# Attention over 16 batches: first scores from f16 heads in pairs on row groups, and a pipeline three batches deep

## What was changed

- First scores take only the f16 high parts of queries and keys (contraction over 32 rows instead of 96). Four quarters of the keys and four copies of the queries lie on four groups of 32 partitions; a unit is a pair of matmuls on two row groups into two neighbouring banks, 401 keys each, and one VectorE reduction covers both banks (16 units a batch, where there were 32 bank reductions).
- The copies come by 9 small DMAs a batch, issued from ScalarE's queue. One of them writes the third 32 rows of the key operand, which VectorE copied before.
- Keys and values are made two batches ahead instead of one, in one bank (3), in key tiles 0 and 4; the values are turned in tile 8. Key and value buffers are threefold. The context still has two buffers, and its next load waits for the keys and values of two batches before.
- Second scores use two single banks (0 and 1) instead of two pairs; the exponent is taken per bank, 512 elements wide, twice as many instructions.
- The loops over batches are written out.

```diff
+KB = 401
-ITEMS = 36
-
-V_STEP = 2
+UNITS = 16
+ITEMS = UNITS + 1
+COPIES = 9
+PVB = 2
+UNITS_AT = (2, 2, 1, 2, 1, 2, 1, 2, 1, 2, 0, 0, 0)
+KV_AT, V_AT, TURN_AT = (0, 4), 8, 10
-        ks = [carve(802, F16) for _ in range(2)]
+        ks = [carve(802, F16) for _ in range(3)]
+        km = [carve(202, F16) for _ in range(2)]
+        qm = [carve(512, F16) for _ in range(2)]
         vt = carve(1602)
-        vv = [carve(KT * DH).rearrange("p (k n) -> p k n", k=KT) for _ in range(2)]
+        vv = [carve(KT * DH).rearrange("p (k n) -> p k n", k=KT) for _ in range(3)]
-        mxp = carve(8 * 4).rearrange("p (i k) -> p i k", i=8)
+        mxp = carve(8 * 2).rearrange("p (i k) -> p i k", i=8)
...
-            def item_bank(b, p):
-                wait(pe, s_itemfree, ITEMS * b + p - 2)
-                return bank(5 + p % 3)
-
-            def kv(b, u, p, first):
+            def kv(b, p):
+
                 if p == 0:
-                    pe.wait_ge(s_ctx[u], first)
-                o = item_bank(b, p)
+                    pe.wait_ge(s_ctx[b % 2], 16 * (b // 2 + 1))
+                    wait(pe, s_vv, b)
+                else:
+                    pe.wait_ge(s_klo, 2 * b + 1)
                 for c in range(DC):
                     for r in range(2):
                         k0, n = BLK[2 * p + r]
-                        last = mm(o[64 * r:64 * r + 64, 0:n], wkv[:, c, :], ctx[u][:, c, k0:k0 + n],
+                        last = mm(ps[64 * r:64 * r + 64, 3, 0:n], wkv[:, c, :], ctx[b % 2][:, c, k0:k0 + n],
                                   start=(c == 0), stop=(c == DC - 1))
-                last.then_inc(s_item, 1)
-
-            def v_there(b):
-
-                item_bank(b, 2)
-                wait(pe, s_khi, 4 * (b + 1))
+                last.then_inc(s_kvp, 1)
 
             def v_turn(b):
-                o = bank(7)
+
+                pe.wait_ge(s_klo, 2 * b + 2)
                 for kt in range(KT):
                     nk = min(P, NKEY - kt * P)
-                    last = nc.tensor.transpose(o[0:nk, 32 * kt:32 * kt + 32], vt[96:128, kt * P:kt * P + nk],
+                    last = nc.tensor.transpose(ps[0:nk, 3, 32 * kt:32 * kt + 32], vt[96:128, kt * P:kt * P + nk],
                                                ident[96:128, 96:128])
+                last.then_inc(s_vt, 1)
+
+            def item_bank(b, n):
+
+                wait(pe, s_itemfree, ITEMS * b + n - 1)
+                return 4 + 2 * ((ITEMS * b + n) % 2)
+
+            def s1(b, n):
+
+                o = item_bank(b, n)
+                i, part = divmod(n, 2)
+                if n == 0:
+                    pe.wait_ge(s_copied, 16 * COPIES * (b + 1))
+                for e in range(2):
+                    g = slice(32 * (2 * part + e), 32 * (2 * part + e) + 32)
+                    last = mm(ps[:, o + e, 0:KB], qm[b % 2][g, i * P:(i + 1) * P], km[b % 2][g, 0:KB], start=True, stop=True)
                 last.then_inc(s_item, 1)
 
-            def s1(b, u, i, part):
-
-                for blk in (2 * part, 2 * part + 1):
-                    k0, n = BLK[blk]
-                    o = item_bank(b, 3 + 4 * i + blk)
-                    if i == 0 and blk == 0:
-                        wait(pe, s_itemfree, ITEMS * b + 2)
-                    mm(o[:, 0:n], qs[0:96, bass.ds(b * 1024 + i * P, P)], ks[u][0:96, k0:k0 + n],
-                       start=True, stop=True).then_inc(s_item, 1)
-
             def turn_max(b):
-                o = item_bank(b, 35)
-                wait(pe, s_mx, b + 1)
-                nc.tensor.transpose(o[0:8, 0:P], mx, ident[:, :]).then_inc(s_item, 1)
-
-            def prepare(b, u, kt, first, product):
-
-                if kt < 2:
-                    kv(b, u, kt, first)
-                if V_STEP < kt <= V_STEP + 8:
-                    s1(b, u, kt - V_STEP - 1, 0)
-                product()
-                if V_STEP < kt <= V_STEP + 8:
-                    s1(b, u, kt - V_STEP - 1, 1)
-                if kt == V_STEP + 9:
-                    turn_max(b)
-
-            def s2(b, u, kt):
+                o = item_bank(b, UNITS)
+                pe.wait_ge(s_mx, b + 1)
+                nc.tensor.transpose(ps[0:8, o, 0:P], mx, ident[:, :]).then_inc(s_item, 1)
+
+            def s2(b, kt, q):
+
+                n = 2 * (KT * b + kt) + q
+                nk = min(P, NKEY - kt * P)
+                wait(pe, s_exp, n - 1)
+                if kt == 0 and q == 0:
+                    pe.wait_ge(s_itemfree, ITEMS * (b + 1))
+                mm(ps[0:nk, n % 2, :], ks[b % 3][0:104, kt * P:kt * P + nk],
+                   qs[0:104, b * 1024 + q * 512:b * 1024 + q * 512 + 512], start=True, stop=True).then_inc(s_s2, 1)
+
+            def pv(b, kt):
                 k = KT * b + kt
-                s = (KT * u + kt) % 2
                 nk = min(P, NKEY - kt * P)
-                wait(pe, s_exp, k - 1)
+                pe.wait_ge(s_exp, 2 * k + 2)
                 if kt == 0:
-                    wait(pe, s_itemfree, ITEMS * (b + 1))
-                for q in range(2):
-                    last = mm(ps[0:nk, 2 * s + q, :], ks[u][0:104, kt * P:kt * P + nk],
-                              qs[0:104, bass.ds(b * 1024 + q * 512, 512)], start=True, stop=True)
-                last.then_inc(s_s2, 1)
-
-            def pv(b, u, kt):
-                k = KT * b + kt
-                s = (KT * u + kt) % 2
-                nk = min(P, NKEY - kt * P)
-                wait(pe, s_exp, k + 1)
-                if kt == 0:
+                    pe.wait_ge(s_vv, b + 1)
                     wait(pe, s_pvfree, b)
-
-
-                for k, a in enumerate((vv[u][0:nk, kt, :], ones[0:nk, 0:DH])):
+                for h, a in enumerate((vv[b % 3][0:nk, kt, :], ones[0:nk, 0:DH])):
                     for j in range(4):
-                        last = mm(ps[32 * j:32 * j + 32, 4, 256 * k:256 * k + 256].rearrange("p (c t) -> p c t", c=DC), a,
-                                  pr[s][0:nk, :].rearrange("p (c j t) -> p c j t", c=DC, j=4)[:, :, j, :],
-                                  start=(kt == 0 and k == 0), stop=(kt == KT - 1 and k == 1))
+                        last = mm(ps[32 * j:32 * j + 32, PVB, 256 * h:256 * h + 256].rearrange("p (c t) -> p c t", c=DC), a,
+                                  pr[k % 2][0:nk, :].rearrange("p (c j t) -> p c j t", c=DC, j=4)[:, :, j, :],
+                                  start=(kt == 0 and h == 0), stop=(kt == KT - 1 and h == 1))
                 last.then_inc(s_pv, 1)
 
-            def batch(b, u, nxt):
-                s2(b, u, 0)
+            pe.wait_ge(s_wkv, 16)
+            pe.wait_ge(s_qlo, 8)
+            kv(0, 0)
+            kv(0, 1)
+            v_turn(0)
+            for n in range(UNITS):
+                if n == 8:
+                    kv(1, 0)
+                if n == 12:
+                    kv(1, 1)
+                s1(0, n)
+            turn_max(0)
+            v_turn(1)
+            for q in range(2):
+                s2(0, 0, q)
+            for b in range(B):
+                n = 0
                 for kt in range(KT):
-                    turn = nxt is not None and kt == V_STEP + 1
-                    if turn:
-                        v_there(b + 1)
-                    if kt + 1 < KT:
-                        s2(b, u, kt + 1)
-                    if turn:
-                        v_turn(b + 1)
-                    if nxt is not None:
-                        prepare(b + 1, 1 - u, kt, nxt, lambda: pv(b, u, kt))
-                    else:
-                        pv(b, u, kt)
-
-            pe.wait_ge(s_wkv, 16)
-            wait(pe, s_qlo, 8)
-            for kt in range(KT):
-                if kt == V_STEP + 1:
-                    v_there(0)
-                    v_turn(0)
-                prepare(0, 0, kt, 16, lambda: None)
-            batch(0, 0, 16)
-            batch(1, 1, 32)
-            with pe.Fori(1, B // 2 - 1) as i:
-                batch(2 * i, 0, 16 * (i + 1))
-                batch(2 * i + 1, 1, 16 * (i + 2))
-            batch(B - 2, 0, 16 * (B // 2))
-            batch(B - 1, 1, None)
+                    nb, nkt = (b, kt + 1) if kt + 1 < KT else (b + 1, 0)
+                    if nb < B:
+                        s2(nb, nkt, 0)
+                    if b + 1 < B and n < n_at(kt):
+                        s1(b + 1, n)
+                        n += 1
+                    if nb < B:
+                        s2(nb, nkt, 1)
+                    if b + 2 < B and kt in KV_AT:
+                        kv(b + 2, KV_AT.index(kt))
+                    if b + 2 < B and kt == V_AT:
+                        v_turn(b + 2)
+                    pv(b, kt)
+                    if b + 1 < B and n < n_at(kt):
+                        s1(b + 1, n)
+                        n += 1
+                    if b + 1 < B and kt == TURN_AT:
+                        turn_max(b + 1)
...
-            def kv(b, u, p):
-                if p == 0:
-                    wait(act, s_pv, KT * (b - 1))
```

(231 more changed lines are left out.)

## The program it belongs to

```python
x = x + _L0_xattn_ref(_layernorm(x, axis=-1), ctx_1024, ctx_1024, L0_xattn_w_q, L0_xattn_w_kv, L0_xattn_w_concat)
...
c = jnp.concatenate([mem, kv], axis=1)
qh = (q @ w_q).reshape(B, L, N_HEAD, D_HEAD).transpose(0, 2, 1, 3)
kvp = c @ w_kv
k, v = (kvp[..., :D_HEAD], kvp[..., D_HEAD:])
attn_score = jnp.einsum('bhid,bjd->bhij', qh, k) / np.sqrt(D_HEAD)
attn_prob = jax.nn.softmax(attn_score, axis=-1)
out = jnp.einsum('bhij,bjd->bhid', attn_prob, v)
out = out.transpose(0, 2, 1, 3).reshape(B, L, D)
return out @ w_concat
```

## Where the time went without the edit

| what | value |
|---|---|
| median of three runs | 1593.52 us |
| the profiled execution's own time | 1610.35 us |
| its span | 1608.3 us |
| TensorE busy | 1397.6 us (87%) |
| VectorE busy | 1057.7 us (66%) |
| ScalarE busy | 719.2 us (45%) |
| GpSimd busy | 226.9 us (14%) |
| TensorE's share of the chain that ended last | 76% |
| mean granted TensorE clock | 0.903 of full speed |

### One profiled run, no edit

One profiled execution on the slowest core, in us unless ns is written; L12 is line 12 of the kernel. 1 busy time (PEld: TensorE's weight loads), 2 busy tenths in 40 slices (PEclk: granted clock), 3 DMA queues, 4 the chain that ended last, 5 costly groups with the idle time before them and its releaser, 6 DMA issues.

```text
span 1608.3 us, 28565 instructions
## 1 busy us (share of the span) xinstructions
PE 1397.6 (87%) x11346; PEld 634.4 (39%) x11346; DVE 1057.7 (66%) x2150; ACT 719.2 (45%) x1047; POOL 226.9 (14%) x169
## 2 busy tenths in 40 slices
PE   4589999999999999936849999997888999999778
PEld 2223333333333333322324454543334545555333
DVE  6897777666667766268779496867644868434642
ACT  2524444554444544365534455552346544453220
POOL 5266555544420000000000000000000000000000
PEclk9679999999899999968978898887899989998879
DMA  6178666565632200001101121111122111111101
GB/s 221 72 272 298 240 215 210 186 220 210 226 143 82 108 0 1 1 26 51 55 26 53 54 80 53 53 53 53 53 79 75 58 53 54 70 63 54 54 35 46
DMA packets 40508, 159.11 MB, mean 99 GB/s; under 512 B 5152, under 2 KB 5536, under 8 KB 38368
## 3 DMA queue, kind: packets, MB, share of 16 engines
q1 hardware_dynamic: 40416, 157.83, 27.2%
HBM read 130.54 MB, written 27.26 MB: 98 GB/s over the span
## 4 chain that ended last, share of the span: by engine, by line
PE 76%; DVE 12%; ACT 7%; issue 3%; POOL 1%; DMA 0%; SPq 0%; DVEq 0%; ACTq 0%; POOLq 0%
PE ps L672 22%; PE ps L533 12%; PE ps L490 7%; PE ps L466 6%; PE ps L518 6%; PE ps L709 4%; PE ps L681 4%; PE ps L595 3%; PE ps L802 3%; PE ps L449 2%; PE ps L866 1%; PE ps L578 1%; DVE wst L1316 1%; DVE arena L1195 1%; DVE arena L1294 1%
## 5 line engine op out<-in xcount | busy, mean ns | idle before, releaser
L933 ACT ACTIVATE arena<-ps 128x1024 f32<-128x1024 f32 (+1 forms) x208 | 211.5, 1024 | 250.7 <-PE ps L518 250.0
L1190 DVE TENSOR_REDUCE arena<-ps 128x1 f32<-128x400 f32 (+1 forms) x512 | 259.2, 567 | 37.8 <-PE ps L490 36.9
L672 PE MATMUL ps<-arena,wh 128*128 128x512 f16 x1024 | 262.2, 415 | 10.6 <-ACT arena L1004 10.6
L672 PEld LDWEIGHTS ps<-arena,wh 128*128 128x128 f16 x1024 | 107.2, 106 | 169.0 <-issue 66.9
L533 PE MATMUL ps<-arena 128*32 128x256 f32 (+1 forms) x1664 | 136.3, 399 | 26.0 <-ACT arena L933 24.8
L490 PE MATMUL ps<-arena 96*128 96x400 f16 (+1 forms) x512 | 147.5, 357 | 0.0
L518 PE MATMUL ps<-arena 104*128 (+2 forms) x416 | 124.5, 387 | 8.7 <-DVE arena L1195 8.7
L533 PE MATMUL ps<-arena,ones 128*32 128x256 f32 (+1 forms) x1664 | 130.0, 383 | 0.0
L1289 DVE TENSOR_TENSOR arena<-arena 128x128 f32<-128x128 f32 x256 | 74.7, 292 | 84.0 <-ACT arena L976 75.6
L672 PE MATMUL ps<-arena,wl 128*128 128x512 f16 x512 | 121.0, 379 | 0.0
L409 POOL TENSOR_TENSOR wl<-wst,wh 128x1024 f16<-128x1024 f32 x52 | 111.7, 2149 | 4.3
(11 more groups left out here) (209 smaller groups left out, 1948.2 us busy)
## 6 DMA issues: line engine op xcount, KB each, us to landing
arena<-in_ctx SPq DMA_DIRECT2D x16, 3202.0 KB, 11.4
wst<-in_w SPq DMA_DIRECT2D x52, 512.0 KB, 7.1
wh<-w SPq DMA_DIRECT2D x46, 512.0 KB, 3.2
wl<-w SPq DMA_DIRECT2D x46, 512.0 KB, 4.1
w<-wh SPq DMA_DIRECT2D x48, 256.0 KB, 4.4
w<-wl SPq DMA_DIRECT2D x48, 256.0 KB, 5.0
x<-in_x SPq DMA_DIRECT2D x8, 256.0 KB, 4.4
out_x<-x SPq DMA_DIRECT2D x8, 256.0 KB, 2.0
```

The lines of the kernel that those rows point to most:

```text
L672: last = mm(bank(j), a[:, c, j % 2, :], b[:, c, :], start=(k == 0), stop=(k == 3 * VC - 1))
L933: f(pr[s][0:nk, :].rearrange("p (q n) -> p q n", q=2), ps[0:nk, 2 * s:2 * s + 2, :], ACT.Exp, scale=SC).then_inc(s_exp, 1)
L1190: V.tensor_reduce(mxp[:, i, k:k + 1], ps[:, 5 + p % 3, 0:w], AX.X, ALU.max).then_inc(s_itemfree, 1)
```

## Measured

The edit cost 6.7% of the run time.

The changed kernel took 1705.11 us (median of 4 runs, 1694.39 to 1721.57) against 1593.99 us: ratio 1.0674, 95% interval 1.0604 to 1.0743. 1566 us had been forecast, within 1532 to 1602. By the medians it is slower by 111 us.

The account below looks back on a forecast made before the run. TensorE was taken to bound the attention: 14 periods of 33.7 us (472), 25 for the batch without keys and 21 for the last, from 117 us, end it at 635, 27 us earlier; 1566 us predicted, between 1532 and 1602.

Parts of the forecast that it names:

- the sum: Attention, one batch's period: TensorE-bound, 35.14 us before, to become about 33.7 us, 1.4 less.
- The two waits for the key remainder: Attention, each batch: second key block and values' turn wait for VectorE's key remainder behind two maxima, about 1.4 us each.
- The gain of the pairs: First scores on TensorE: 6.9 us a batch become 16 units of about 0.17 us, 2.7 us; net saving 2.1 us.
- The charge: TensorE, array's shape changing between neighbours: about 0.08 us for each of some 26 added changes, 2.1 us a batch.
- The start: Before the second scores: second batch of keys, copies' landing and earlier context load delay them some 16 us, to 117 us.
- the old waits at the turn of the batch: TensorE between batches: the 2.2 us of waits a period would go, as keys come two batches ahead.
- The reduction over two banks: VectorE in attention: 802 elements should take about 0.99 us, 16 us a batch, still under TensorE.

## Afterwards

### Why the prediction was wrong

**The main cause.** The loss lies in the attention, which ended 105 us later: 40 us in the start, 74 us in thirteen batch periods of 41.6 instead of 35.9 us, less 8 us at the end. The periods are longer because small operations were put into the program order of a half-idle engine just ahead of work that TensorE needs next, twice: nine DMA issues ahead of ScalarE's exponents, and two maxima ahead of VectorE's key remainder. Undoing the first (the copies issued from SyncE's queue) took the time from 1705.1 to 1648.4 us; undoing the second as well (the remainder made ahead of the maxima) took it to 1584.0 us, 0.9% below the kernel before. The waits cost twice: TensorE's idle time, and, in most periods, stretches at half clock.

**The step that failed first: ScalarE was left out of the sum.** The forecast read ScalarE as 17.6 of 35.1 us busy and put no price on the nine DMA issues. In the trace they take 0.5 to 1.3 us each, do not count as busy time, and held one exponent back for 6.9 us; TensorE, with two single banks ahead of the exponents, waited 4.4 us a batch (61.3 us in 14 waits). Nine such issues alone, added to the kernel before, cost 50 us; spread over six key tiles on the same queue, they let the changed kernel run in 1635.9 us without that wait. The Trainium skill says that DMAs issued from several engines share the same 16 DMA engines and that this only saves the sequencer's time to initiate them, "which is usually small relative to the DMA itself" (DMA: Bandwidth & Descriptors, Issuing engines are not separate DMA queues). Here it was not small: an issue took 0.5 to 1.3 us, against a median of about 2 us from issue to landing for the same copies on SyncE's queue (from 300 to 400 us), and nine in a row took 7.3 us. The measurement decides.

**The clock had no term.** The forecast took all prices at full clock. After the 4.99 us wait the granted clock was 0.50 for 6.5 us, and over a period 0.84 to 0.92. Per period the account of the kernel after is: 32.3 us of work at full clock (measured with the copies moved), 5.8 us idle, 3.5 us of clock, 41.6 in all (35.83 us mean busy time less 32.3 gives the clock's part). The forecast had 30.9 + 2.8 + 0 = 33.7; it missed 1.4 us of work, 3.0 of waiting and 3.5 of clock. The trace of before held a sign of the last: three of its own thirteen periods had a clock of 0.87 to 0.91 and took 38.1 to 39.7 instead of 35.1 us.

**The two waits for the key remainder were sized rightly and judged wrongly.** About 1.4 us each had been forecast, and 1.36 us each was measured, once the exponents no longer hid one of them. But 2.7 us a batch, 38 us in 14, were taken as a minor price; removing them by a change of order gave 64 us (55 us between the profiled runs), since the periods had a clock of 0.87 to 1.00 with them and 1.00 in eleven of thirteen without.

**The gain of the pairs was mis-sized.** The forecast let the pairs save 2.1 us of TensorE a batch: 4.2 us because a pair would take only its 401 columns, 0.17 us, less 2.1 us for changes of the array's shape. That the two matmuls run at once held: a pair is 0.34 us long in the timeline, where two with full rows are 0.51. But it took 0.28 us from neighbour to neighbour, so the first scores fell from 6.9 to 4.5 us a batch, by 2.4 and not 4.2. The charge was about right: a second score between pairs and products took 0.32 instead of about 0.22 us, and TensorE's work fell only from 32.97 to 32.33 us, so some 1.8 us went back. Against the same pipeline with 96-row first scores, 32.42, the pairs save 0.1 us. The Trainium skill states that changing the tiling mode drains TensorE (TensorEngine Tiling (Array Packing), Key Properties); the traces fit it, though they do not show the drain itself: second score, first scores, second score took 0.92 us with pairs and 0.89 us with full rows, although the pair alone is the shorter.

**The start cost 40 us, not 16.** The forecast let the second scores begin 16 us later. They began 22 us later (122.4 instead of 100.7 us), and the first batch ended 40 us later (178.1 instead of 138.2). Part of the first is shown in the chain of waits at the start of the kernel after:

```profile
86.81 0.60 ACTq L939
...
92.16 2.23 DMA arena<-arena
...
94.43 0.57 PE ps L503 x3
```

The first batch's copies alone put 7.6 us (86.81 to 94.43) ahead of the first scores, and in the same pipeline with 96-row first scores and no copies the first batch ended 9 to 10 us earlier. The second batch's keys, made in between, came next in that chain (4.7 and 5.6 us); 7.8 us return at the end, in the period without keys. The other 18 us were lost inside the first batch: TensorE waited 2.8 us for the second batch's copies to land, 4.4 us for a maximum that stood behind VectorE's constants for later stages, 1.4 us for the key remainder and 4.1 us for an exponent behind the nine issues, and its granted clock was 0.67 from 100 to 140 us and 0.80 from 140 to 180, where it had been 0.92 and 1.00. Moving the constants away, tried with the later copies on SyncE's queue, did not shorten the start. What each of these is worth by itself was not measured.

**What was right.** The direction of the pipeline: with the copies on SyncE's queue and the remainder first, a period is 33.0 us on average ((603.91 - 174.42) / 13) against 35.9 before, and the old waits at the turn of the batch are gone. The start takes back most of it. That 33.0 lies near the 33.7 forecast is luck: the forecast had 30.9 us of work and 2.8 of waits, the run 32.6 and 0.4; with the waits left in, a period at full clock was 35.06 us. The reduction over two banks was forecast at 0.99 us and measured 0.991 us.

### What to carry to other kernels

Price what is put into a half-idle engine's program order, not only its busy share: a DMA issue of 0.6 us is invisible in busy time and delays whatever stands behind it; if several are needed, spread them, or give them to a queue that feeds nobody. Where one engine hands over through one or two buffers, put the operation that releases the bound engine ahead of the ones that only keep up; on top of the moved copies that was worth 55 to 64 us here. Before splitting matmuls into smaller tiles of the array, time the neighbours too: what the pairs saved by running at once (0.34 against 0.51 us) was paid back between one shape and the next.

### What was not expected of the hardware

- A DMA issue of 32 partitions on ScalarE's queue took 0.51 to 1.33 us of that queue, and nine in a row held the next exponent back for 6.9 us.
- With two idle stretches of only 1.36 us a batch, whole periods of the same work had a granted clock of 0.87, 0.91, 0.95 or 1.00, and took 35.03 to 39.67 us; without them eleven of thirteen had 1.00 and took 32.35 to 32.98 us.
- A 512-column second score took about 0.22 us between first scores of 96 rows and 0.32 us between pairs on row groups; ahead of the products on column groups it took 0.31 us even after full rows.
